# A megakernel's second cross attention: squares of the queries on ScalarE, one scale as a column, clears and two row copies on GpSimd

## The diff under test

The queries are no longer copied out of their banks: ScalarE squares them there (behind its steps 5 and 6), the vector engine sums the squares and later multiplies straight from the bank. The product of the two scale vectors is held as a column of 128 rows and multiplied in where the transposed queries are copied into their buffers. The two buffers of 128x1024 are cleared by GpSimd at the start of its list. Three copies of latent rows were made by the vector engine one after another; two of them go to GpSimd, behind its step 4.

```diff
+                if n in (5, 6):                      # ScalarE
+                    k = n - 5
+                    act.wait_ge(projected.sem, projected.at(k + 1))
+                    act.activation(qsq[k], q_banks[k], ACT.Square).then_inc(squared_q.sem, 1)
...
+            for a in both_qb:                        # GpSimd
+                pool.memset(a, 0.0).then_inc(cleared.sem, 1)
             norm.on_gpsimd(pool)
             for n in range(NB * NK):
                 inverse_norm(n)
+                if n == 4:
+                    pool.wait_ge(normed.sem, normed.at(2))
+                    for b in (0, 2):
+                        pool.tensor_copy(rows[0:T, b, NK - 1, :],
+                                         lat[b // 2][(b % 2) * T:(b % 2 + 1) * T, :]).then_inc(lat_rows.sem, 1)
...
             def scale_queries(k):                    # VectorE
                 dve.wait_ge(rnorm.sem, rnorm.at(k + 1))
-                link(dve.tensor_tensor(heads(q[k]), heads(q[k]), q_rnorm(k).unsqueeze(2).broadcast_to((P, 8, 64)), ALU.mult))
-                dve.tensor_tensor(heads(q[k]), heads(q[k]), M.w("x1_q_scale").unsqueeze(1).broadcast_to((P, 8, 64)),
+                dve.tensor_tensor(heads(q[k]), heads(q_banks[k]), q_rnorm(k).unsqueeze(2).broadcast_to((P, 8, 64)),
                                   ALU.mult).then_inc(scaled.sem, 1)
 
             def measure_queries(k):
-                dve.wait_ge(projected.sem, projected.at(k + 1))
-                link(dve.tensor_copy(q[k], q_banks[k]))
-                link(dve.tensor_tensor(qsq[k], q[k], q[k], ALU.mult))
+                dve.wait_ge(squared_q.sem, squared_q.at(k + 1))
                 link(dve.tensor_reduce(q_norm2(k), heads(qsq[k]), AX.X, ALU.add))
                 dve.tensor_scalar(q_norm2(k), q_norm2(k), 1e-24, None, ALU.max).then_inc(norm2.sem, 1)
 
             def form_queries(k):
                 dve.wait_ge(q_turned.sem, q_turned.at(k + 1))
+                if k == 0:
+                    dve.wait_ge(cleared.sem, cleared.at(2))
                 for h in range(2):
                     r = slice(64 * h, 64 * (h + 1))
                     for b in range(2):
                         src = q_banks[k][r, :].rearrange("p (c t) -> p c t", t=P)[:, :, b * T:(b + 1) * T]
-                        ins = dve.tensor_copy(qb[2 * k + b][r, :, 64 * h:64 * (h + 1)], src)
+                        ins = dve.tensor_scalar(qb[2 * k + b][r, :, 64 * h:64 * (h + 1)], src, M.w("x1_q_scale")[r, :], None,
+                                                ALU.mult)
                 ins.then_inc(formed.sem, 1)
...
             dve.wait_ge(normed.sem, normed.at(2))
-            for b in range(3):
-                latent_rows(b)
+            dve.tensor_copy(rows[0:T, 1, NK - 1, :], lat[0][T:2 * T, :]).then_inc(lat_rows.sem, 1)
             key_step(3)
-            for a in both_qb:
-                ins = dve.memset(a, 0.0)
-            link(ins)
             for n in range(4, NK + 2):
...
-        "x1_q_scale": row(w["L1_xattn_q_scale"]), "x1_k_scale": row(w["L1_xattn_k_scale"]),
+        "x1_q_scale": col(np.tile(np.asarray(w["L1_xattn_q_scale"]), 2)), "x1_k_scale": col(np.tile(np.asarray(w["L1_xattn_k_scale"]), 2)),
```

More of the change, by code:

```diff
@@ L1669, in cross1 @@
             "q_turned", "ctx_var", "ctx_rstd", "ctx_shift", "lat_rows", "masks", "queries_formed"))
+    squared_q, cleared = M.count("x1_q_squared"), M.count("x1_queries_cleared")
     seen_in = M.count("x1_seen0_loaded")
@@ L2056, in keep, with last_latent_rows @@
                                 M.psD[:, 0:P].rearrange("p (h t) -> p h t", t=T)).then_inc(kept.sem, 1)
-            def latent_rows(b):
-                if b >= 3:
-                    dve.wait_ge(weighed.sem, weighed.at(4 * (b - 2)))
+            def last_latent_rows():
+                b = NB - 1
+                dve.wait_ge(weighed.sem, weighed.at(4 * (b - 2)))
+                dve.wait_ge(lat_rows.sem, lat_rows.at(b))
                 dve.tensor_copy(rows[0:T, b % 3, NK - 1, :],
@@ L2157, in _ @@
                 if s == 6:
-                    latent_rows(3)
+                    last_latent_rows()
                 for n in steps[1:]:
@@ L2164, in cross1 @@
         c.passed(1)
-    for c in (normed, projected, norm2, rnorm, scaled, q_turned, formed):
+    for c in (normed, projected, norm2, rnorm, scaled, q_turned, formed, squared_q, cleared):
         c.passed(2)
```

## What the kernel has to compute

```python
x = layer_norm(x, ln_x_w, ln_x_b)                  # context, 1601 rows
latents = layer_norm(latents, ln_l_w, ln_l_b)      # 64 rows
q = latents @ Wq                                   # 8 heads of 64
kv = jnp.concatenate([x, latents], axis=1) @ Wkv
k, v = jnp.split(kv, 2, axis=-1)
q, k, v = map(to_heads, (q, k, v))
q = l2norm(q) * q_scale
k = l2norm(k) * k_scale
sim = jnp.einsum('bhid,bhjd->bhij', q, k) * 8.0
sim = jnp.where(full_mask, sim, max_neg)
attn = softmax(sim)
out = jnp.einsum('bhij,bhjd->bhid', attn, v).transpose(0, 2, 1, 3).reshape(b, m, 512)
return layer_norm(out @ Wo, ln_o_w, ln_o_b)
```

## The kernel as it stood

| | before |
|---|---|
| median of 3 runs | 4341.28 us |
| lowest, highest | 4339.81, 4343.02 us |
| profiled execution: time, span | 4335.8, 4334.2 us |
| TensorE busy | 3467.7 us, 80% of the span |
| VectorE busy | 2742.0 us, 63% |
| ScalarE busy | 2159.7 us, 50% |
| GpSimd busy | 1095.0 us, 25% |
| first pass, second cross attention starts | 382.3 us |
| its last query copy ends, its first scores wait | 425.8, 431.3 us |

### Profiler output for the unedited kernel

How to read it: one execution, slowest core, us unless ns; L and a number is a source line. 1 busy time by engine, 2 the same in 40 slices (tenths; PEclk the granted TensorE clock), 3 DMA queues, 4 the chain that set the end, 5 groups by cost and what they waited for, 6 DMA issues and landing times. The chain is left out here.

```text
span 4334.2 us, 67288 instructions
## 1 busy us (share of the span) xinstructions
PE 3467.7 (80%) x24908; PEld 2512.9 (58%) x24996; DVE 2742.0 (63%) x6737; ACT 2159.7 (50%) x4170; POOL 1095.0 (25%) x689
## 2 busy tenths in 40 slices
PE   3777897899577798789857779879976777987996
PEld 2445565677344565677634546567754464666774
DVE  2887653476688664357678866435767866633675
ACT  2883652343477464244457646324436855632442
POOL 0553530000244453000035355100004525510000
PEclk9998998899699899799979889989988988998997
DMA  6451012010354002000144300300015510020001
GB/s 213 69 69 41 18 49 70 8 31 21 46 70 85 12 20 96 21 16 24 33 61 56 73 20 12 116 1 23 16 33 73 73 43 20 20 108 1 24 16 34
DMA packets 108118, 198.67 MB, mean 46 GB/s; under 512 B 9442, under 2 KB 84108, under 8 KB 105868
## 3 DMA queue, kind: packets, MB, share of 16 engines
q1 hardware_dynamic: 107788, 194.25, 20.2%
HBM read 141.23 MB, written 0.52 MB: 33 GB/s over the span
## 5 line engine op out<-in xcount | busy, mean ns | idle before, releaser
L211 POOL TENSOR_TENSOR stat<-stat,weights 128x2 f32<-128x2 f32 (+1 forms) x52 | 35.1, 675 | 2157.8 <-DVE stat L201 2061.6
L735 DVE TENSOR_SCALAR_CACHE_REDUCE arena<-scores_banks 128x1024 f32<-128x1024 f32 (+1 forms) x512 | 486.5, 988 | 46.0 <-PE scores_banks L546 45.4
L703 POOL TENSOR_TENSOR arena<-arena 128x1601 f32<-128x1601 f32 x120 | 431.8, 3598 | 327.8 <-DVE arena L748 327.8
L646 ACT ACTIVATE arena<-arena,small 128x1601 f32<-128x1601 f32 x256 | 418.9, 1636 | 140.8 <-DVE small L738 137.7
L1941 POOL TENSOR_TENSOR row_numbers<-row_numbers,weights 128x8 f32<-128x8 f32 (+1 forms) x224 | 378.6, 1691 | 367.1 <-DVE row_numbers L1989 364.8
L298 PE MATMUL bank_d<-arena,ctx_rows 128*128 128x128 f32 (+3 forms) x3536 | 423.0, 277 | 2.1 <-DVE weights L2405 2.1
L298 PEld LDWEIGHTS bank_d<-arena,ctx_rows 128*128 128x128 f32 (+1 forms) x3536 | 405.3, 192 | 2.9 <-DVE weights L2405 2.9
L546 PE MATMUL scores_banks<-arena,weights 128*128 128x512 bf16 (+1 forms) x936 | 243.7, 346 | 123.5 <-DVE arena L735 79.7
L1988 DVE TENSOR_REDUCE row_numbers<-weights 128x8 f32<-128x512 f32 (+1 forms) x224 | 152.9, 683 | 201.2 <-ACT weights L1869 137.9
L314 ACT ACTIVATE arena<-arena,small 128x1601 f32<-128x1601 f32 x136 | 222.5, 1636 | 85.3 <-DVE small L349 85.0
L1798 PE MATMUL bank_d<-arena,weights 128*128 128x128 f32 (+2 forms) x1792 | 225.5, 280 | 13.8 <-DVE small L2039 6.7
(11 more groups left out here) (481 smaller groups left out, 8143.5 us busy)
## 6 DMA issues: line engine op xcount, KB each, us to landing
arena<-weights SPq DMA_DIRECT2D x256, 150.1 KB, 4.5
weights<-in_weights SPq DMA_DIRECT2D x8, 4096.0 KB, 12.9
ctx_cols<-in_ctxT SPq DMA_DIRECT2D x34, 800.5 KB, 7.3
ctx_rows<-in_ctx SPq DMA_DIRECT2D x34, 768.0 KB
arena<-weights SPq DMA_DIRECT2D x128, 100.1 KB, 4.6
arena<-in_experts SPq DMA_DIRECT2D x4, 3072.0 KB, 10.0
weights<-in_weights SPq DMA_DIRECT2D x1, 11791.0 KB, 42.9
arena<-in_ctxT SPq DMA_DIRECT2D x8, 800.5 KB
```

The source lines that it names most:

```text
L646: act.activation(buf(u, s), buf(u, s), ACT.Exp, bias=negmax_col(u, s), accum_out=first_total(u) if s == 0 else second_total(u)).then_inc(p ...
L703: pool.tensor_tensor(buf(u, 0), buf(u, 0), buf(u, 1), ALU.add).then_inc(weights.sem, 1)
L735: dve.tensor_scalar(buf(u, s)[:, a:e], M.psS[:, a:e], 1.0, None, ALU.mult, ALU.max, accum_out=max_col(u, s, p)).then_inc(used.sem, 1)
```

## Forecast, written ahead of the run

In the first 42 us of the second cross attention, vector engine, GpSimd and a ring through all engines alternate as limit; 2.3 us gained less 0.8 for clears gives 1.5 a pass, 6 in four: 4335 us, range 4328 to 4344.

## Measured

Run time stayed within half a per cent, up by 0.33%.

The changed kernel takes 4351.92 us (median of 8 runs, 4347.70 to 4356.27) against 4338.49 us (8 runs, 4334.82 to 4343.02): 13.4 us more, a ratio of 1.0033 with a 95% interval of 1.0024 to 1.0043. The forecast was 4335 us, 4328 to 4344.

A forecast was written before the change was run, and what follows sets the result against it.

The forecast's parts named there:

- The change acts only on the first 42 us of the second cross attention: Second cross attention, four passes: only its first 42 us change; vector engine, GpSimd and a ring through all engines alternate as limit.
- The gain on the vector engine: From 400.06 to 413.35 us: each half loses a copy, square and multiply, 4.1 us in all; gain about 2.3 us a pass.
- GpSimd's six powers: Steps 6 to 9 and two query norms, 1.64 us each, 9.8 us; with dependences 11 us for the 13.3.
- whole: Behind the stretch of 13.3 us, the ring through TensorE and ScalarE shifts forward by the full 2.3 us a pass.
- The clears on GpSimd: Block start: both clears last 2 to 4 us, delaying the first normalisation 0.2 to 2.3 us, likeliest 0.8, a pass.
- The sum: Over four passes: 2.3 - 0.8 = 1.5 us a pass, 6 us in all, so 4335 us.
- The copies with a scale column: Copies of queries into their buffers: should take what the plain copies take, so no cost was counted.

## Looking back

### Why the prediction was wrong

**The step that failed: "The change acts only on the first 42 us of the second cross attention".** The prediction weighed only the instructions that the diff moves, and put everything behind those 42 us at nothing. But the diff also turned two 64-column rows of weights into single columns, which moved every later region of the weights array by 504 bytes. GpSimd's 128x512 multiply and add on the value rows, untouched by the diff, went from 1.09 to 1.28 us there, and this is the main cause of the loss. With 126 unused columns put back, and every moved instruction as changed, the kernel took 4333.07 us; as changed it took 4351.92. The kernel before with nothing but its regions moved took 4357.07 us against 4338.93. With the unused columns further on, ahead of the layer-2 weights, so that only the value rows' region and what lies behind it stood as before, it took 4333.51. So the layout cost 18 to 19 us, and the work that was moved gained 5.9 (95% interval about 3 to 11).

**Why 0.19 us an instruction costs so much.** In 12 key steps of a pass GpSimd also scales rows: it does power, multiply, add. In nine of them the rows are 128x512, and where GpSimd has no gap such a round grew from 3.98 to 4.35 us. The vector engine is tied to it. In each key step it takes a small maximum of 128x8 whose result the power needs, 0.17 us long, but 36 of the 192 in the changed kernel started beside GpSimd's multiply or add, and every one of them ended 25 to 32 ns behind that instruction, the longest after 1.19 us. In the kernel before there were 16 of these, up to 0.82 us, and with the layout restored 24. The multiply that makes TensorE's next keys stands behind. From the first maximum of scores of one sequence to that of the next, the changed kernel fell behind the one with the layout restored by 0.6, 0.9 and 0.8 us in the first pass, and by 1.3, 1.8 and 2.2 us in the second.

**How much of it is clock.** In the first and fourth pass both kernels had the same granted clock over the whole cross attention, 0.97, and the changed one was 2.6 us longer. If the slower rows cost that much in every pass, an estimate from these two, they make 10.4 of the 17.8 us between the two profiles' cross attentions. The other 7.4 came in the second and third pass, with a granted clock of 0.95 against 0.97 and 0.98. In the second, four transposes took 1.06 us in place of 0.60, near the ratio of TensorE's two levels of 1.2 and 2.4 GHz, behind a wait of 1.17 us for keys. The Trainium skill, page "TensorE: Matmul & The Clock Gate", Part 1, tells that the clock follows how busy TensorE has been lately. This trace does not go against it, but shows that this one wait does not decide: in the first pass it was 1.16 us, and the transposes took 0.60.

**The address was legal and still dear.** The Trainium skill, page "SBUF — State Buffer", section "Operand start alignment", asks of a 4-byte operand that it start at a multiple of 4 bytes. Both layouts do. Their times differ all the same, 1.09 and 1.28 us.

**The gain on the vector engine: right.** The prediction took 4.1 us of vector work out of a stretch of 13.3 us, with GpSimd's six powers as the next limit, and put the gain at 2.3 us a pass. The first copies of queries started 2.3 us earlier in the first pass, counted from the start of the cross attention, and the vector engine then waited 1.11 us for a power.

**That this gain carries on "whole": wrong for the kernel as changed.** Its first maximum of scores came 0.9 us earlier, since TensorE's first six score matmuls took 5.32 us in place of 3.95, the same instructions at a lower clock; the slower rows took the rest, and the cross attention of the first pass was 279.0 us long, before 278.9. With the layout restored the six matmuls still took 5.20 us, but 60.1 us in place of 61.4 lay between the first maxima of the first two sequences, and the pass ended 2.5 us earlier. Over four passes the cross attention then took 1103.7 us against 1115.9, 3.1 us a pass less. Part of that is clock, 0.97 and 0.98 against 0.95.

**The clears on GpSimd: over-sized.** The prediction charged 0.2 to 2.3 us a pass, likeliest 0.8. The two took 0.95 us each, a little under the 2 to 4 us estimated for both, and the power that they stood before did start 0.85 us later (1.90 us into the cross attention in place of 1.05). But the normalisation that needs it did not: it started at 2.64 us in place of 2.55, since the vector engine was summing the first keys meanwhile, and those keys were multiplied at 4.94 in place of 4.86. That is 0.1 us a pass. The prediction also feared that the clears slow the vector engine beside them. One instruction was slowed: a step of 128x2 that started beside the second clear took 1.02 us in place of 0.17 and ended with it; the vector engine had been idle for 0.79 us behind that step before. With the clears back on the vector engine and the layout restored the kernel took 4333.66 us, 0.6 from the other. That they cost nothing where they stood was right within that.

**The sum, put together again.** Forecast were 6 us faster; with the layout restored 5.9 were measured. That the two agree is luck, as the terms were others. In the profiles 12.2 us were gained in the cross attention, where 6 were forecast, and 9.6 lost again in the layers between its passes, which the change does not touch. Between its last instruction of one pass and its first of the next lay 785.9, 785.8 and 786.2 us in the profile before, and 788.6, 790.4 and 788.5 with the layout restored. One place of that is the self attention of layer 0, second pass: 32 equal matmuls on TensorE, first in the profile before, then with the layout restored:

```profile
1409.49 3.98 PE L997 MATMUL bank_d<-arena 128*128 128x32 f32 x32
```

```profile
1407.48 6.88 PE L997 MATMUL bank_d<-arena 128*128 128x32 f32 x32
```

The granted clock in the 30 us around it was 0.65 before and 0.56 then:

```profile
1390.00:1420.00 30.00, 19.80 (x218) 16.28 (x219) 20.22 (x64) 11.07 (x23) 3.84 (x3) 0.65 0.28 106
```

```profile
1390.00:1420.00 30.00, 21.65 (x214) 18.33 (x214) 18.56 (x55) 10.24 (x22) 2.60 (x2) 0.56 0.22 92
```

This group runs eight times in the program. One of the eight took 6.9 us in the profile before, two in that of the changed kernel, and three in each of the four profiles of the changed kernel with the rows back in a fast place. So the loss is no accident of one execution. Three were slow in the kernel before with its regions moved as well, whose cross attention is longer; so why the clock falls there stays open.

**The copies with a scale column: nearly right.** They were to take what plain copies take. Four took 1.77 us in place of 1.51, 0.48 each in place of 0.41; over both halves 0.5 us a pass that the sum left out.

### What to carry to other kernels

Read the data layout in a diff as closely as the instructions: a block that shrinks moves all that lies behind it, and an engine without slack there can pay for it. When a kernel slows down, compare the durations of the instructions that nobody touched before looking for new waits, and undo the layout alone with unused columns. Look at means beside medians: an instruction that is only sometimes held up by another engine keeps its median. A gain in one stage is not yet a gain at the end where TensorE's clock moves: here 12.2 us in the stage were 5.9 us in the time.

### What the runs showed of the hardware

GpSimd's two-input fp32 instruction on 512 columns takes 1.09 us or 1.28 us, its add on 128 columns 0.41 or 0.46, with one source and the output moved by 504 bytes and the other source in place; moved by 32 bytes it takes 1.09 on 512. VectorE's and ScalarE's instructions on regions that moved by the same 504 bytes kept their medians within 6 ns. VectorE's in-place maximum of 128x8 fp32 with a constant takes 0.17 us; of the 192 in a run, all that started beside a GpSimd multiply or add of 128x512 (16 before, 36 in the changed kernel, 24 with the layout restored) ended 25 to 32 ns behind it, and none of the others took longer than 0.18 us. A GpSimd clear of 128x1024 fp32 took 0.95 us, VectorE's 0.91.
